# Preparing a stage's weights inside the search loops before and after it, in an eight-stage FP32 kernel

**Trace summary.** How to read it: one execution, slowest core, us unless ns; L and a number is a source line. 1 busy time by engine, 2 the same in 40 slices (tenths; PEclk the granted TensorE clock), 3 DMA queues, 4 the chain that set the end, 5 groups by cost and what they waited for, 6 DMA issues and landing times.

```text
span 3638.7 us, 50394 instructions
## 1 busy us (share of the span) xinstructions
PE 2964.6 (81%) x18610; PEld 1737.3 (48%) x18610; DVE 2587.6 (71%) x4515; ACT 1659.0 (46%) x2581; POOL 853.8 (23%) x1293
## 2 busy tenths in 40 slices
PE   3899899883778888388888643899999999998998
PEld 1333466662344444166666521444444444444565
DVE  4799769999756565688888735677777777776433
ACT  3000044444335555048788853444444444455343
POOL 2444200000000000025666661222222222221000
PEclk8899999996889999699999866999999999999999
DMA  7222112121201010300000003000000000002000
GB/s 260 83 85 70 33 56 65 60 63 53 62 22 24 23 24 10 124 1 1 1 1 1 1 20 121 7 6 1 6 7 1 6 7 1 7 28 68 12 17 17
DMA packets 52642, 132.51 MB, mean 36 GB/s; under 512 B 6416, under 2 KB 19536, under 8 KB 51152
## 3 DMA queue, kind: packets, MB, share of 16 engines
q1 hardware_dynamic: 43216, 96.11, 8.6%
q10 hardware_dynamic: 9216, 33.56, 3.0%
HBM read 119.03 MB, written 4.19 MB: 34 GB/s over the span
## 4 chain that ended last, share of the span: by engine, by line
PE 37%; DVE 17%; issue 10%; ACT 7%; POOL 1%; DMA 1%; SPq 0%; DVEq 0%; ACTq 0%; POOLq 0%
PE psum L1091 11%; PE psum L1890 4%; PE psum L2349 3%; PE psum L2390 3%; ACT area_g L1963 3%; PE psum L1902 2%; PE psum L2374 2%; DVE area_c L2017 2%; PE psum L1313 2%; PE psum L1332 2%; PE psum L2359 2%; DVE area_a L1649 2%; PE psum L1292 1%; PE psum L1921 1%; DVE small L2656 1%
## 5 line engine op out<-in xcount | busy, mean ns | idle before, releaser
L1963 ACT ACTIVATE area_g<-area_a 128x2048 bf16<-128x2048 f32 x156 | 310.6, 1996 | 36.7 <-DVE area_a L2035 29.3
L1890 PE MATMUL psum<-area_c,ident_bf 128*128 128x128 bf16 x3584 | 245.4, 232 | 92.3 <-DVE area_c L2017 92.2
L2656 DVE TENSOR_REDUCE small<-psum 128x1 f32<-128x384 f32 (+1 forms) x256 | 159.0, 621 | 189.4 <-PE psum L2350 189.4
L513 PE MATMUL psum<-area_b,area_g 128*128 128x512 f32 x640 | 279.9, 597 | 16.1 <-DVE area_g L462 8.1
L172 POOL TENSOR_TENSOR rstd<-mean_var,eps_col 128x2 f32<-128x2 f32 x65 | 16.3, 251 | 1155.5 <-DVE mean_var L579 527.4
L1890 PEld LDWEIGHTS psum<-area_c,ident_bf 128*128 128x128 bf16 x3584 | 228.3, 105 | 121.4 <-DVE area_c L2017 114.7
L657 PE MATMUL psum<-xT_high,area_a 128*128 128x256 f16 x1024 | 238.0, 281 | 1.4 <-DVE xT_low L594 1.4
L657 PE MATMUL psum<-xT_low,area_a 128*128 128x256 f16 x1024 | 237.5, 280 | 0.0
L2349 PE MATMUL psum<-area_b,stage 128*128 128x512 f32 (+1 forms) x512 | 234.5, 540 | 0.0
L1091 PE MATMUL psum<-area_a,xT_high 128*128 128x512 f16 x640 | 195.0, 387 | 42.2 <-DVE partial_sums L2589 40.3
L2500 ACT ACTIVATE area_g<-psum 128x384 f16<-128x384 f32 (+1 forms) x256 | 139.3, 544 | 168.7 <-PE psum L2359 166.6
(11 more groups left out here) (385 smaller groups left out, 7322.3 us busy)
## 6 DMA issues: line engine op xcount, KB each, us to landing
stage<-in_w ACTq DMA_DIRECT2D x24, 512.0 KB, 4.4
stage<-in_w SPq DMA_DIRECT2D x24, 512.0 KB, 3.7
area_g<-in_toeplitz SPq DMA_DIRECT2D x32, 256.0 KB, 3.4
area_b<-in_ctxT SPq DMA_DIRECT2D x16, 512.0 KB, 4.0
area_b<-area_b SPq DMA_DIRECT2D x24, 256.0 KB, 3.7
x_stream<-in_x SPq DMA_DIRECT2D x4, 1024.0 KB, 9.0
area_c<-in_ctxT SPq DMA_DIRECT2D x4, 1024.0 KB, 15.8
area_g<-in_ctx SPq DMA_DIRECT2D x8, 512.0 KB, 4.8
```

Of the source, the lines that this page charges most:

```text
L513: last = nc.tensor.matmul(psum[:, 4 * par + m, :], toep[:, par, (m - k) * P:(m - k + 1) * P], kv[:, par, k, :], start=(k == 0), stop=(k == m))
L1890: last = nc.tensor.matmul(psum[:, 1, t_ * P:(t_ + 1) * P], identb[:, :], above5[:, t_, c * P:(c + 1) * P], start=(c == 0), stop=(c == KE - 1))
L1963: nc.scalar.activation(junk5[t_], z5[b % 3][:, t_, :], ACT.Sign, bias=fine5[:, par, t_:t_ + 1], scale=-1.0, accum_out=signs5[:, t_:t_ + 1] ...
L2656: nc.vector.tensor_reduce(nmax6[:, n % 2:n % 2 + 1], psum[:, 2 + n % 2, 0:nk], AX.X, ALU.min).then_inc(sig("nmax6_ready"), 1)
```

**Starting point.**

| what | value |
|---|---|
| time, median of three | 3640.35 us |
| time of the profiled execution | 3640.45 us |
| its span in the profile | 3638.7 us |
| mean granted TensorE clock | 0.93 |
| PE busy | 2964.6 us (81%) |
| DVE busy | 2587.6 us (71%) |
| ACT busy | 1659.0 us (46%) |
| POOL busy | 853.8 us (23%) |
| DMA, mean | 36 GB/s |

**Computes.**

```python
# stage 5: the Top-k feed-forward of the third layer (2048 neurons, k = 204)
z = x_flat @ ternary_quant(W_syn).T + b_syn
topv, _ = jax.lax.top_k(z, k)
hidden = jnp.where(z >= topv[:, -1:], jax.nn.relu(z), 0.0)
out = hidden @ ternary_quant(W_out).T + b_out
out = layernorm(x + out, gamma, beta)
# stage 6: the attention of the fourth layer (16 heads on 4 key/value heads, head size 128)
q, k, v = x @ wq, x @ wk, x @ wv            # q, k: RMS norm, then rotary embedding
k_ctx, v_ctx = ctx @ wk_ctx, ctx @ wv_ctx   # k_ctx: RMS norm
out = softmax(q @ concat(k_ctx, k).T * scale + causal) @ concat(v_ctx, v) @ wo
# stage 7: a feed-forward with sign weights
x = x + gate * out
```

**Change tried.** In stage 5 DVE prepares the eight `w2_syn` chunks (in the order 0, 2, 4, 6, 1, 3, 5, 7) and goes on to period -1; TensorE waits for four chunks before the first projection and for all eight before the third. The eight `w2_out` chunks are prepared in steps 0 to 7 of period 0. For stage 6, scales are computed at the start of period 8 (`B`), twelve chunks are split by DVE alone in its steps 1 to 12, four in steps 1 to 4 of period 9, and the tables in step 10 of period 9. Stage 6 no longer waits for the end of stage 5 as a whole: the context's load waits for the last output product, and waits for `x5_added` stand where the stream is read. Buffers of stages 6 and 7 change places. The `w3_o` chunks are split two at a time in the second half of the first batch's projections.

```diff
@@ -229,7 +230,7 @@
                             steps.append((add_chunk(places, len(steps)), 1, k, c))
             n1 = len(steps)
             for k, m in enumerate(mats):
-                for c in range(m[1]):
+                for c in (m[5] if len(m) > 5 else range(m[1])):
                     steps.append((add_chunk(places, len(steps)), 2, k, c))
             return mats, steps, n1
...
-        def prep_chunks(dve, chain, prep, hi_count):
+        def ternary_chunk(dve, chain, prep, n):
             mats, steps, n1 = prep
-            for j, pas, k, c in steps:
-                if pas == 1 or mats[k][2] == "sign":
-                    continue
-                m = mats[k]
-                if m[2] == "ternary":
-                    dve.wait_ge(*chunk_loaded(j))
-                    chain.link(nc.vector.tensor_scalar(prep_tmp[:, j % 2, :], staged[j][1], S1(f"dn_{m[0]}"), None, ALU.is_lt))
-                    nc.vector.scalar_tensor_tensor(out=m[3][:, c * CH:(c + 1) * CH], in0=staged[j][1],
-                                                   scalar=S1(f"up_{m[0]}"), in1=prep_tmp[:, j % 2, :], op0=ALU.is_gt,
-                                                   op1=ALU.subtract).then_inc(sig("stage_free"), 1)
-                else:
-                    hi_count[0] += 1
-                    dve.wait_ge(sig("prep_high"), hi_count[0])
-                    nc.vector.scalar_tensor_tensor(out=m[4][:, c * CH:(c + 1) * CH], in0=staged[j][1],
-                                                   scalar=S1(f"s_{m[0]}"), in1=m[3][:, c * CH:(c + 1) * CH], op0=ALU.mult,
-                                                   op1=ALU.subtract).then_inc(sig("stage_free"), 1)
+            j, pas, k, c = steps[n]
+            m = mats[k]
+            dve.wait_ge(*chunk_loaded(j))
+            chain.link(nc.vector.tensor_scalar(prep_tmp[:, j % 2, :], staged[j][1], S1(f"dn_{m[0]}"), None, ALU.is_lt))
+            nc.vector.scalar_tensor_tensor(out=m[3][:, c * CH:(c + 1) * CH], in0=staged[j][1],
+                                           scalar=S1(f"up_{m[0]}"), in1=prep_tmp[:, j % 2, :], op0=ALU.is_gt,
+                                           op1=ALU.subtract).then_inc(sig("stage_free"), 1)
+
+        def split_chunk(dve, chain, prep, n):
+            mats, steps, n1 = prep
+            j, pas, k, c = steps[n]
+            m = mats[k]
+            dve.wait_ge(*chunk_loaded(j))
+            high = m[3][:, c * CH:(c + 1) * CH]
+            chain.link(nc.vector.tensor_scalar(high, staged[j][1], S1(f"s_{m[0]}"), None, ALU.mult))
+            nc.vector.scalar_tensor_tensor(out=m[4][:, c * CH:(c + 1) * CH], in0=staged[j][1], scalar=S1(f"s_{m[0]}"), in1=high,
+                                           op0=ALU.mult, op1=ALU.subtract).then_inc(sig("stage_free"), 1)
...
-        prep5 = add_prep(5, [("w2_syn", 8, "ternary", flat(area_b, 0, 8192), None),
+        prep5 = add_prep(5, [("w2_syn", 8, "ternary", flat(area_b, 0, 8192), None, (0, 2, 4, 6, 1, 3, 5, 7)),
...
+            for j, pas, k, c in prep6[1][:2]:
+                load_chunk(sp, j, prep6[0][k][0], c)
+            sp.wait_ge(sig("above5_ready"), B * COARSE * TT)
+            sp.dma_start(norm_w6[:, 0, :], row("qn_w")).then_inc(sig("tables_loaded"), 16)
+            sp.dma_start(norm_w6[:, 1, :], row("kn_w")).then_inc(sig("tables_loaded"), 16)
+            sp.dma_start(tri_raw, t["c_tri"]).then_inc(sig("tables_loaded"), 16)
+            for j, pas, k, c in prep6[1][2:]:
+                load_chunk(sp, j, prep6[0][k][0], c)
+            sp.wait_ge(sig("count5_ready"), B * FINE * TT)
+            sp.dma_start(rope6[:, 0], t["c_rope"]).then_inc(sig("tables_loaded"), 16)
+            sp.dma_start(rope6[:, 1], t["c_rope"]).then_inc(sig("tables_loaded"), 16)
...
+                if p == B:
+                    prep_pool(pool, 6, 6)
...
-            pe.wait_ge(sig("weights_ready"), 2)
...
+                if b == 0 and n in (0, 2):
+                    pe.wait_ge(sig("stage_free"), prep5[1][2 * n + 3][0] + 1)
...
+                if b == 0 and n == 0:
+                    pe.wait_ge(sig("stage_free"), prep5[1][-1][0] + 1)
...
+                if p == B:
+                    prep_pe(pe, 6, 6)
...
-            prep_chunks(dve, dc, prep5, None)
-            dve.wait_ge(sig("stage_free"), prep5[1][-1][0] + 1)
-            nc.vector.tensor_copy(part[:, 30:31], S1("k5")).then_inc(sig("weights_ready"), 1)
+            for n in range(8):
+                ternary_chunk(dve, dc, prep5, n)
...
+                if p == B:
+                    prep_dve(dve, dc, prep6, 6, None)
                 for k in range(COARSE):
                     if live(p):
                         for t_ in range(TT):
                             compare(p, t_)
+                    if p == 0 and k < 8:
+                        ternary_chunk(dve, dc, prep5, 8 + k)
+                    if p == B and 1 <= k < 13:
+                        split_chunk(dve, dc, prep6, k - 1)
+                    if p == B + 1 and 1 <= k < 5:
+                        split_chunk(dve, dc, prep6, k + 11)
+                    if p == B + 1 and k == 10:
+                        tables6(dve, dc)
...
-            dve.wait_ge(sig("x5_added"), TT * B)
             dc.settle()
-            dve.sem_inc(sig("stage_done"), 1)
...
+        quad6 = pair + [(2 + n, view(area_g, 8192 + 4096 * n, [CH])) for n in range(2)]
+        prep6 = add_prep(6, [("w3_v", 2, "split", flat(area_b, 0, 2048), flat(area_b, 4096, 2048)),
+                             ("w3_vc", 2, "split", flat(area_b, 8192, 2048), flat(area_b, 12288, 2048)),
+                             ("w3_q", 8, "split", flat(area_b, 32768, 8192), flat(area_c, 16384, 8192)),
+                             ("w3_k", 2, "split", flat(area_a, 0, 2048), flat(area_a, 4096, 2048)),
+                             ("w3_kc", 2, "split", flat(area_a, 8192, 2048), flat(area_a, 12288, 2048))], quad6, True)
+        prep6o = add_prep(6, [("w3_o", 8, "split", flat(area_c, 0, 8192), flat(area_a, 32768, 8192))],
+                          [(n, view(a, at_, [CH])) for n, (a, at_) in enumerate(((area_b, 24576), (area_b, 28672), (area_a, 24576),
+                                                                                   (area_a, 28672)))], True)
...
-            for j, pas, k, c in prep6[1][:2]:
-                load_chunk(sp, j, prep6[0][k][0], c)
-            sp.wait_ge(sig("stage_done"), 2)
-            for j, pas, k, c in prep6[1][2:4]:
-                load_chunk(sp, j, prep6[0][k][0], c)
-            sp.dma_start(norm_w6[:, 0, :], row("qn_w")).then_inc(sig("tables_loaded"), 16)
-            sp.dma_start(norm_w6[:, 1, :], row("kn_w")).then_inc(sig("tables_loaded"), 16)
-            sp.dma_start(tri_raw, t["c_tri"]).then_inc(sig("tables_loaded"), 16)
-            sp.dma_start(rope6[:, 0], t["c_rope"]).then_inc(sig("tables_loaded"), 16)
-            sp.dma_start(rope6[:, 1], t["c_rope"]).then_inc(sig("tables_loaded"), 16)
-            for j, pas, k, c in prep6[1][4:]:
-                load_chunk(sp, j, prep6[0][k][0], c)
-            for j, pas, k, c in prep6o[1][:4]:
-                load_chunk(sp, j, prep6o[0][k][0], c)
-            sp.wait_ge(sig("weights_ready"), 3)
+            sp.wait_ge(sig("y5_ready"), TT * B)
...
+                if b == 0:
+                    for j, pas, k, c in prep6o[1][:4]:
+                        load_chunk(sp, j, prep6o[0][k][0], c)
...
+        def tables6(dve, dc):
...
+            dc.settle()
+            nc.vector.tensor_copy(part[:, 30:31], S1("q6")).then_inc(sig("weights_ready"), 1)
...
-            prep_pool(pool, 6, 6)
...
-            prep_pe(pe, 6, 6)
-            pe.wait_ge(sig("weights_ready"), 3)
+            pe.wait_ge(sig("weights_ready"), 2)
...
+                    pe.wait_ge(sig("stats5_ready"), TT * B)
...
-            prep_act(act, prep6, 6, None)
-            act.wait_ge(sig("weights_ready"), 3)
+            act.wait_ge(sig("weights_ready"), 2)
...
-                output_high(j)
+                if j >= 4:
+                    output_high(2 * j - 8)
+                    output_high(2 * j - 7)
...
+            act.wait_ge(sig("x5_added"), TT * B)
...
-            prep_dve(dve, dc, prep6, 6, HI6)
-            dve.wait_ge(sig("tables_loaded"), 208)
...
-            prep_chunks(dve, dc, prep6, HI6)
-            dve.wait_ge(sig("stage_free"), prep6[1][-1][0] + 1)
-            dc.settle()
-            nc.vector.tensor_copy(part[:, 30:31], S1("q6")).then_inc(sig("weights_ready"), 1)
...
@@ -2702,19 +2717,19 @@
             query_begin(0)
             query_end(0)
             key_out(0, 0)
-            output_low(0)
             value_low(0, 1)
+            dve.wait_ge(sig("x5_added"), TT * B)
             x_stats(1)
-            output_low(1)
             for j in (2, 4, 6):
                 key_begin(0, j)
                 key_end(0, j)
                 key_out(0, j)
-                output_low(j)
                 value_low(0, j + 1)
-                output_low(j + 1)
```

(99 more changed lines are left out.)

5 lines of the change are left out of this document (removed).

**Forecast.** The prediction took the core to wait for weights at the start of stage 5 and at the passage to stage 6. Net gains of 11 and 41 us took 3640 to 3588 us, range 3574 to 3603.

**Outcome.** New time over old: 0.9893, so faster.

The changed kernel takes 3604.23 us (median of four, 3601.69 to 3607.00), the kernel before 3639.97 us beside it: ratio 0.9893, 95% interval 0.9880 to 0.9906, a gain of about 36 us. The profiled execution took 3601.69 us, its span is 3599.9 us.

A forecast was written before the change was run, and what follows sets the result against it.

The forecast's parts named there:

- Start of stage 5, 19 us off the path: Before stage 5's first projections: eight chunks leave the path, 16 us, and two projections overlap the second four chunks, 3 us more.
- The other eight chunks in the first search, 8 us back: Period 0 of stage 5: output-weight chunks overrun six of eight steps by 1 to 1.5 us, 8 us given back.
- The passage, 50 us: Between stages 5 and 6: projecting during the last batch's normalisation moves the first rotation from 2223.8 to about 2174, 50 us gained.
- Twelve splits under a period paced by ACT, nothing charged, and 1 us for the scales: Period 8: twelve 2 us DVE splits cost nothing under ACT's passes; scales delay GpSimd's first narrowing by 1 us.
- Four splits ahead of the last batch's low parts, 5 us: Period 9: four splits on DVE ahead of the last batch's selection and low parts give 5 us back.
- Output weights split four at a time, 3 us: Output weights, bunched four at a time, lengthen the first projections: 3 us given back.
- the forecast's 52: Whole kernel: forecast gain, net 11 us at the start of stage 5 and net 41 us at the passage to stage 6.
- The rival: All 24 moved chunks land on the chain, 48 us, plus 10 us waiting for output weights: about 3645 us; slower, chance 0.03.

**Why the prediction was right in direction and in its main mechanism, and 16 us too low.**

The main cause of the measured gain is that the sixteen splits of the last attention's weights no longer stand between the two stages. With them and the tables put back there alone the kernel took 3629.07 us against 3604.23 us: 25 us of the 36 us gained. In the trace that stretch grew by 39.4 us, while the two stretches that had hidden the splits shrank by 4.4 and 9.8 us. With all sixteen ternary chunks of stage 5 put back ahead of its first projection alone, the kernel took 3609.08 us, so another 5 us of the gain are the start's. The rest (scales and loads that start earlier, no wait for the last addition to the stream) no run isolates.

Point by point, in the forecast's order:

- **Start of stage 5, 19 us off the path.** Right, a little high: from the first prepared chunk to the first fold the time fell from 58.1 to 41.4 us, by 16.7 us. Eight chunks at 1.98 us are 15.9 us. The 3 us for the two overlapped projections came to under 1 us. The projections left on the chain are 3.0 us shorter (11.74 against 14.70 us), but DVE goes on to statistics (1.21 us) before it drains the first projection, and 2.4 us lie between its last chunk and those projections where 0.2 us lay.
- **The other eight chunks in the first search, 8 us back.** Right: 7.6 us. With all sixteen chunks first again, this stretch took 68.8 us in place of 76.3, and the start 16.5 us more.
- **The passage, 50 us.** Right: the gap between the last addition to the stream and the first rotation went from 50.1 us to nothing, with 5.2 us of loading the rotation tables and 3.7 us of tables and scales on DVE that stood in it and that the forecast did not name; from the last output products to that rotation 48.9 us were gained.
- **Twelve splits under a period paced by ACT, nothing charged, and 1 us for the scales.** This step failed. ACT's passes are 2.0 us each and were not slower, but ACT takes its next threshold from GpSimd, and the splits held up GpSimd's small operations: the two that follow each comparison of counts took 0.42 and 0.33 us on average, in place of 0.20 us before the change and 0.19 us without splits in the search. The last search took 62.3 us in place of 56.0. Without splits in it, it took 57.9 us, so 4.4 us are the splits' and about 1.9 us the scales'. With the splits replaced by statistics instructions of the same length, which read one tensor and write a few numbers, it took 57.3 us and those two operations 0.19 us, so it is not DVE's time that costs. Moving the splits by one step, away from DVE's selections, changed nothing (62.0 us). Some of ACT's waiting is older: DVE's selections hold GpSimd up in the kernel before too, where an operation of this search lasted 2.79 us. The step took an engine that paces a stretch to be the only one whose time matters there.
- **Four splits ahead of the last batch's low parts, 5 us.** The place was named, the size was half: 9.6 us. Four splits are 8.1 us at the 0.75 + 1.28 us of a split where GpSimd rests; beside GpSimd's additions they took up to 3.9 us each. With the four moved behind the low parts, the stretch went from 27.4 to 18.1 us, against 17.9 us before the change; 5.5 us of that came back behind it, where the splits and tables now stood ahead of the last batch's normalisation.
- **Output weights split four at a time, 3 us.** About right: everything behind the first rotation took 2.5 us longer. No run isolates it.

Together: -16.7 + 7.6 - 0.1 + 6.3 + 9.6 - 48.9 + 2.5 and 1.0 us ahead of the first chunk make -38.8 us in the profiled spans; the medians differ by 35.7 us. Of the 13 us missing from the forecast's 52 in the spans, 9.9 us are the two last mis-sized terms in periods 8 and 9 (5.3 and 4.6 us), 2.3 us the start, 1.0 us the part ahead of it. The other 3 us of the median are within its spread from run to run.

The rival, in which all 24 moved chunks land on the chain and the kernel ends at 3645 us, came true in part: 7.6 + 4.4 + 9.6 = 21.6 us of chunks came back where it had 48. Its 10 us of waiting for the output weights did not come: everything behind the first rotation took 2.5 us longer. Its sum up to there leaves 8 us of gain, and the 13 us of slower searches between that and 3645 us had no price in it.

**What to carry to other kernels.**

Work moved under another engine's stretch need not be free: ask which engines take part in that stretch's loop, and whether each moved instruction can run beside their operations. Here splits on DVE held up GpSimd's small operations in ACT's loop, and statistics instructions of the same length did not. Put moved work behind the last instruction that the next engine waits for: four splits ahead of the low parts cost 9.6 us, and behind them, under 10.5 us of matmuls, 5.5 us, since work that the next stage needs stood behind them in turn. And price both sides of a gap between stages that holds only preparation: here 50.1 us of gap gave 48.9 us, and the splits that left it cost 4.4 + 9.6 us where they went.

**What the runs showed of the hardware that was not expected.**

- DVE and GpSimd held one another up. While DVE ran an instruction with two inputs in SBUF (L341, L2081), a GpSimd operation on 128x1 lasted 1.25 to 2.70 us in place of 0.19 to 0.39 us, to within 0.1 us of the end of a DVE instruction. A split's conversion (L340), which has one tensor input, held GpSimd as well: the operation of 2.70 us began beside L2081, stayed blocked through the conversion that DVE started at 2076.40, and ended with it. DVE's 128x1024 conversion grew from 0.75 to 1.75 us beside a GpSimd addition. Beside statistics instructions with one input, the same GpSimd operations kept 0.19 us. The Trainium skill, "SBUF — State Buffer", section "Who interferes with whom", says that a DVE instruction with two SBUF inputs contends with a GpSimd instruction that reads SBUF. The same page of the Trainium skill, section "Summary: rules for kernel authors", says of such a pair, and of a DVE instruction in a 2-port mode beside GpSimd, that the second one to issue "fully blocks" until the first finishes. The traces agree for the two-input instructions: the blocked operations end with a DVE instruction, and they are shown as busy and not as idle. Whether the conversion ran in a 2-port mode, no trace here shows.
- A short wait of TensorE was followed by half clock. With the four splits behind the low parts, TensorE stood still for 4.2 us after 10.4 us of work at a granted clock of 1.00, and its next 5.4 us were granted 0.50, the 1.2 GHz level; in the changed kernel, where the same matmuls follow at once, they had 1.00. That is 13 matmuls in 5.4 us, against 25 in 5.2 us in the changed kernel. The windows of the kernel with the four splits behind (us, busy and count of PE, PEld, DVE, ACT, POOL, then clock, DMA share, GB/s):

```profile
2155.30:2165.70 10.40, 10.40 (x49) 4.52 (x47) 9.86 (x10) 0.95 (x2) 4.83 (x3) 1.00 0.00 0
2165.70:2169.90 4.20, 0.04 (x2) 0.01 (x1) 3.99 (x24) 0.00 (x0) 0.00 (x0) 0.86 0.63 211
2169.90:2175.30 5.40, 5.40 (x13) 1.95 (x14) 4.48 (x8) 1.40 (x3) 2.82 (x5) 0.50 0.80 323
```
